# Unmasked residual into the convolution, and a new order of units, spreads and the kernels' chain

### Which function is being tuned?

```python
def _L0_cond_ref(x, condition, weights):
    W = weights[condition]
    return jnp.einsum('bct,bcd->bdt', x, W)
...
def _L0_ffn_ref(x, qweight, weight_scale, weight_zero_point, bias):
    w = _dequantize(qweight, weight_scale, weight_zero_point)   # 6-bit codes
    return jnp.einsum('bsk,nk->bsn', x, w) + bias
...
def _L1_cond_ref(u, length, log_dt, C, log_A_real, A_imag, D):
    mask = (jnp.arange(Lq) < length[:, None]).astype(u.dtype)
    u_m = u * mask[:, None, :]
    kernel = _get_kernel(log_dt, C, log_A_real, A_imag, Lq)
    n = 2 * Lq
    k_f = jnp.fft.rfft(kernel, n=n)
    u_f = jnp.fft.rfft(u_m, n=n)
    y = jnp.fft.irfft(u_f * k_f, n=n)[..., :Lq]      # causal convolution over t
    y = y + u_m * D[:, None]
    return y * mask[:, None, :]
...
def _L1_ffn_ref(x, qweight, lut4, lut8, bias):
    mask = jnp.linalg.norm(x, axis=-1) > 64.0
    y_l = jnp.einsum('bsi,oi->bso', x, dequant_kbit(qweight, lut4, 4))
    y_h = jnp.einsum('bsi,oi->bso', x, dequant_kbit(qweight, lut8, 8))
    return jnp.where(mask[..., None], y_h, y_l) + bias
...
x = x + _L0_ffn_ref(_L0_cond_ref(x, itok_B_0_15, L0_cond_weights), ...)
x = x + _L1_ffn_ref(_L1_cond_ref(x, itok_B_8_3872, ...), ...)     # x: (32, 64, 1024)
```

### What does the change do?

The tensors x1m and mask_in, their constants and the 16 maskings are gone; the convolution reads the residual x1t and waits for x1_ok. The masking of its result by mask_row stays. The predicated copy of the upper half of x1t over the lower (128x2048), which stood before the convolution, stands behind it. The fourth mix (j = 3) stands behind tile 6 in place of 7. The numbers of units, the places of matches, spreads, of the waves' chain, of the bit planes (FOURS_AT), of the copy of the kernels and of the added skip, and of the loads of low words change. X_OUT, the number of strips under way, stays 3. The semaphore masks_ok is renamed factors_ok.

```diff
--- before.py
+++ after.py
@@ -41,28 +41,26 @@
 TILES = [(h, k) for h in range(2) for k in range(KT)]
 NT = len(TILES)
 
-MIX_AFTER = {3: 2, 7: 3}
+MIX_AFTER = {3: 2, 6: 3}
 TURN_AFTER = {5: 2, 7: 3}
-UNITS_UP_TO_TILES = (2, 4, 1, 1, 0)
-UNITS_AFTER_TILE = (0, 0, 1, 0, 2, 1, 0, 1, 0, 2, 0, 2, 1, 5, 1, 2)
-UNITS_IN_CONV = ((1, 0, 2, 0), (1, 0, 1, 1), (0, 0, 2, 0), (0, 0, 1, 2))
-MASKS_AHEAD = (0, 0, 0, 0, 0, 0, 0, 1, 0, 0, 0, 1, 0, 0, 1, 0)
-MASKS_BEHIND = (0, 0, 0, 0, 0, 0, 0, 6, 1, 0, 0, 0, 1, 2, 0, 3)
-ANGLES = (2, 1)
-ROUNDED = ((5, 0), (5, 0), (5, 1))
-DAMPED = (6, 0)
+UNITS_UP_TO_TILES = (2, 1, 2, 2, 1)
+UNITS_AFTER_TILE = (0, 0, 2, 0, 1, 1, 0, 2, 0, 2, 0, 2, 1, 5, 1, 1)
+UNITS_IN_CONV = ((2, 1, 1, 0), (2, 0, 1, 0), (0, 1, 2, 0), (0, 0, 1, 2))
+ANGLES = (4, 1)
+ROUNDED = ((5, 0), (5, 0), (6, 0))
+DAMPED = (7, 1)
 WEIGHTED = (10, 0)
 WAVE_AFTER = 9
 KERNELS_AT = 12
-COPIED_AT = 11
-SKIP_ADDED_AT = 12
+COPIED_AT = 10
+SKIP_ADDED_AT = 11
 FIRST_SPREAD_AT = 5
-LATE = (4, 9, 10)
-MATCH_BEHIND = (0, 0, 2, 2, 0, 0, 0, 0, 0, 2, 2)
-SPREAD_BEHIND = (0, 0, 4, 2, 0, 2, 4, 6, 0, 2, 2)
-FOURS_AT = 2
+LATE = (4, 7)
+MATCH_BEHIND = (0, 0, 0, 2, 0, 0, 2, 2, 0, 0, 4)
+SPREAD_BEHIND = (2, 2, 4, 2, 4, 2, 4, 6, 0, 2, 4)
+FOURS_AT = 1
 STORE_FOURS_AT = 2
-LOW_WORDS_AT = (5, 7)
+LOW_WORDS_AT = (5, 5)
 X_OUT = 3
 RAWS = (0, 2, 1, 3)
 SLOT = (0, 2, 3, 1)
@@ -113,11 +111,9 @@
         "small_all", r_const, [("lpar", 6 * D, F32), ("code_mask", LOW, I32), ("bitsel", 1, I32), ("own_block", GO, F32),
                                ("shift", 1, F32), ("d_skip", D // 4, F32), ("step_no", STEPS, F32),
                                ("cond_all", B, I32), ("set_no", 1, F32)])
-    const_all, (ident, ones, len_bc, tid, chan0, len_row, bias1, half_sel) = packed(
-        "const_all", r_const + 768, [("ident", P, F32), ("ones", P, F32), ("len_bc", B, I32), ("tid", KT, I32),
-                                     ("chan0", 3 * KT, F32), ("len_row", 1, I32), ("bias1", OT, F32),
-                                     ("half_sel", 1, I32)])
-    mask_in = const("mask_in", [P, KT, B], F32)
+    const_all, (ident, ones, chan0, len_row, bias1, half_sel) = packed(
+        "const_all", r_const + 768, [("ident", P, F32), ("ones", P, F32), ("chan0", 3 * KT, F32),
+                                     ("len_row", 1, I32), ("bias1", OT, F32), ("half_sel", 1, I32)])
     len_f = const("len_f", [P, 1], F32)
     norm2 = const("norm2", [P, GROUPS], F32)
     norm_seen = const("norm_seen", [P, 1], F32)
...
@@ -669,7 +664,7 @@
             high_of_h(1)
             store(7)
             sums_of_h(0)
-            act.wait_ge(masks_ok, 1)
+            act.wait_ge(factors_ok, 1)
             zero_points(0)
             zero_points(1)
             act.wait_ge(leaves, 4)
@@ -856,13 +851,13 @@
                     pe.wait_ge(ld_t[TOGETHER * q + i], 16)
                 for j in range(KT):
                     if q == 0:
-                        pe.wait_ge(x1m_ok, KT + 1 + j)
+                        pe.wait_ge(x1_ok, KT + 1 + j)
 
                     for a, b in ((j * P, T // 2), (max(j * P, T // 2), T)):
                         for i in range(TOGETHER):
                             if a < b:
                                 blocks = toep(TOGETHER * q + i)[:, a // P - j:b // P - j, :]
-                                last = mm(banks(0)[32 * i:32 * i + 32, a:b], x1m[:, TOGETHER * q + i, j, :], blocks,
+                                last = mm(banks(0)[32 * i:32 * i + 32, a:b], x1t[:, j, (TOGETHER * q + i) * B:(TOGETHER * q + i + 1) * B], blocks,
                                           start=(j == 0), stop=(b == (j + 1) * P))
                     if j in (1, 3):
                         units(f"conv{q}{'mn'[j // 2]}")
@@ -1143,15 +1138,13 @@
                 dve.drain()
                 fraction(fr2[:], wdt[:], 0.5 / TAU, t1[:]).then_inc(angles_ok, 1)
 
-            def masks_and_zero_points():
+            def factors_of_zero_points():
 
                 dve.wait_ge(ld_const, 16)
-                tt(mask_in[:], tid[:].unsqueeze(2).to_broadcast([P, KT, B]),
-                   len_bc[:].unsqueeze(1).to_broadcast([P, KT, B]), ALU.is_lt)
                 v.tensor_copy(len_f[:], len_row[:])
                 ts(nzs[:], zero0, 32.0, -1.0, ALU.subtract, ALU.mult)
                 dve.drain()
-                tt(nzs[:], nzs[:], scale0, ALU.mult).then_inc(masks_ok, 1)
+                tt(nzs[:], nzs[:], scale0, ALU.mult).then_inc(factors_ok, 1)
 
             def low_of_h(j):
 
@@ -1169,7 +1162,7 @@
             unit(2)
             spread(1)
             rest_of_lut(1, 1)
-            masks_and_zero_points()
+            factors_of_zero_points()
             unit(3)
             unpack(0)
             unit(4)
@@ -1184,25 +1177,6 @@
             low_of_h(1)
             spread(2)
 
-            def masked(m):
-
-                h, k = TILES[m]
-                x = x1t[:, k, :].rearrange("p (d b) -> p d b", b=B)[:, :, h * HB:(h + 1) * HB]
-                tt(x1m[:, :, k, h * HB:(h + 1) * HB], x,
-                   mask_in[:, k, h * HB:(h + 1) * HB].unsqueeze(1).to_broadcast([P, D, HB]), ALU.mult).then_inc(x1m_ok, 1)
-
-            masks_made = [0]
-
-            def masks(count):
-
-                if count:
-                    dve.drain()
-                for m in range(masks_made[0], masks_made[0] + count):
-                    if m == 0:
-                        dve.wait_ge(mix_mm, 3)
-                    masked(m)
-                masks_made[0] += count
-
             def chain(place):
 
                 if place == ANGLES:
@@ -1222,7 +1196,6 @@
                 x = x1t[:, k, :].rearrange("p (d b) -> p b d", b=B)[:, h * HB:(h + 1) * HB, :]
                 stt(x, ps[:, 2 + n % 2, 0:HR].rearrange("p (b d) -> p b d", d=D), scale0[:, k:k + 1], x,
                     ALU.mult, ALU.add).then_inc(x1_ok, 1)
-                masks(MASKS_AHEAD[n])
                 if n in (0, 1):
                     unpack(n + 2)
                 spread_due()
@@ -1237,14 +1210,10 @@
                 if n == SKIP_ADDED_AT:
                     dve.wait_ge(k_cp, 1)
                     tt(kernels[:, :, 0], kernels[:, :, 0], d_skip[:], ALU.add).then_inc(k_ev, 1)
-                masks(MASKS_BEHIND[n])
                 if n == FIRST_SPREAD_AT:
                     matches(DIRECT)
                     dve.drain()
                     spread(DIRECT)
-
-            lower, upper = (x1t[:, i * OT:(i + 1) * OT, :].rearrange("p k r -> p (k r)") for i in range(2))
-            v.copy_predicated(lower, half_sel[:].to_broadcast([P, OT * R]), upper)
 
             dve.wait_ge(ld_iota, 16)
             ts(mask_row[:], mask_row[:], len_f[:], None, ALU.is_lt)
@@ -1266,6 +1235,10 @@
                 tt(xc[1][:, :, q * P:(q + 1) * P], banks(2).rearrange("p (k r) -> p k r", r=P),
                    xc[0][:, :, q * P:(q + 1) * P].bitcast(F32), ALU.subtract).then_inc(xl_ok, 1)
                 units(f"conv{q}b")
+
+            lower, upper = (x1t[:, i * OT:(i + 1) * OT, :].rearrange("p k r -> p (k r)") for i in range(2))
+            v.copy_predicated(lower, half_sel[:].to_broadcast([P, OT * R]), upper)
+
             for o in range(OT):
                 units(f"out{o}0a")
                 units(f"out{o}0b")
...
```

More of the change, by code:

```diff
@@ L162, in x_in @@
         return xin[i][:, half * 512:(half + 1) * 512]
-    x1m = nc.alloc_sbuf_tensor_at("x1m", [P, D, KT, B], F32, offset=r_x)
     yo = [nc.alloc_sbuf_tensor_at(f"yo{i}", [P, R], F32, offset=r_x + 2048 * i) for i in range(2)]
@@ L242, in program @@
     diag_ok, hsum_mm, hsum_ok, xb_ok = (sem(n) for n in ("diag_ok", "hsum_mm", "hsum_ok", "xb_ok"))
-    ffn0, x1_ok, x1m_ok = sem("ffn0"), sem("x1_ok"), sem("x1m_ok")
+    ffn0, x1_ok = sem("ffn0"), sem("x1_ok")
     conv_mm, y_ok, xt_mm, xh_ok, xl_ok = (sem(n) for n in ("conv_mm", "y_ok", "xt_mm", "xh_ok", "xl_ok"))
@@ L251, in program @@
     whi_ok, wlo_ok = sem("whi_ok"), sem("wlo_ok")
-    main1, yo_ok, masks_ok = sem("main1"), sem("yo_ok"), sem("masks_ok")
+    main1, yo_ok, factors_ok = sem("main1"), sem("yo_ok"), sem("factors_ok")
     AFTER = dict(zip(("start", "mix0", "turn0", "mix1", "turn1"), UNITS_UP_TO_TILES))
@@ L1360, in layout @@
     m["const_all"] = side_by_side(
-        np.eye(P, dtype=np.float32), np.ones((P, P), np.float32), np.tile(lengths.reshape(1, B), (P, 1)),
-        (np.arange(KT)[None] * P + (P - 1 - p)[:, None]).astype(np.int32), chan0,
+        np.eye(P, dtype=np.float32), np.ones((P, P), np.float32), chan0,
         np.tile(lengths.reshape(B, 1), (P // B, 1)), f["L1_ffn_bias"][mine].reshape(OT, P).T,
```

### What did one profiled run look like?

How to read it: one execution, slowest core, us unless ns; L and a number is a source line. 1 busy time by engine, 2 the same in 40 slices (tenths; PEclk the granted TensorE clock), 3 DMA queues, 4 the chain that set the end, 5 groups by cost and what they waited for, 6 DMA issues and landing times.

```text
span 259.9 us, 9339 instructions; the slowest of 8 cores (251.7 to 259.9 us)
## 1 busy us (share of the span) xinstructions
PE 224.7 (86%) x4138; PEld 185.3 (71%) x4138; DVE 166.4 (64%) x380; ACT 95.2 (37%) x219; POOL 45.3 (17%) x63
## 2 busy tenths in 40 slices
PE   3648479689996897964959999999999999999995
PEld 3644475587994897964858575658568888888884
DVE  3873985959999999872835984474765694232202
ACT  3625256396445572632103118070247301012000
POOL 1005600032221402110000001600005920007000
PEclk9999777899999999985668999999999999999999
DMA  7999999987632320329989453280200001001011
GB/s 174 301 301 339 285 274 326 316 289 204 164 64 82 92 55 5 67 38 198 135 245 229 173 126 124 59 289 9 63 3 3 3 3 43 3 0 43 0 40 42
DMA packets 19016, 33.83 MB, mean 130 GB/s; under 512 B 1920, under 2 KB 14480, under 8 KB 18848
## 3 DMA queue, kind: packets, MB, share of 16 engines
q1 hardware_dynamic: 12160, 24.49, 32.2%
q10 hardware_dynamic: 6816, 8.75, 13.6%
HBM read 31.06 MB, written 2.17 MB: 128 GB/s over the span
## 4 chain that ended last, share of the span: by engine, by line
PE 56%; DVE 18%; DMA 11%; DVEq 7%; issue 5%; SPq 1%; ACT 1%; POOL 0%; ACTq 0%; POOLq 0%
PE ps L743 18%; PE ps L900 17%; PE ps L865 12%; DMA xin<-in_x 6%; PE ps L830 5%; DVE ps L996 5%; DMA lo_direct<-in_lo 4%; DVE onehot L978 3%; DVEq L995 2%; PE ps L876 2%; DVE x1t L1223 1%; DVE y_sb L1261 1%; PE ps L776 1%; DVE lo_direct L960 1%; DVE front L938 1%
## 5 line engine op out<-in xcount | busy, mean ns | idle before, releaser
L743 PEld LDWEIGHTS ps<-bd,onehot 128*128 128x128 fp8e4 x3072 | 82.7, 98 | 25.8 <-issue 18.0
L743 PE MATMUL ps<-bd,onehot 128*128 128x36 bf16 x3072 | 86.0, 181 | 16.9 <-issue 7.1
L996 DVE COPY_PREDICATED ps<-hi_words,ps 128x384 f32<-128x384 uint8 (+1 forms) x132 | 50.7, 387 | 37.1 <-PE ps L743 29.7
L579 ACT ACTIVATE w<-ps 128x96 f32<-128x96 f32 (+1 forms) x88 | 16.9, 244 | 113.8 <-DVE ps L996 113.5
L900 PE MATMUL ps<-xc,w_hi 128*128 128x512 f32 (+1 forms) x144 | 42.6, 373 | 0.0
L830 PE MATMUL ps<-ht,q_t 128*128 128x256 f32 x256 | 38.0, 308 | 3.0 <-issue 1.6
L830 PEld LDWEIGHTS ps<-ht,q_t 128*128 128x128 f32 x256 | 35.3, 212 | 4.4 <-ACT q_t L546 1.8
L865 PE MATMUL ps<-strips,x1m 128*32 128x512 f32 (+3 forms) x336 | 32.4, 487 | 0.0
L447 POOL TENSOR_TENSOR w_lo<-w,w_hi 128x1024 fp32r<-128x1024 f32 x8 | 19.2, 2431 | 72.9 <-ACT w_hi L605 72.9
L900 PEld LDWEIGHTS ps<-xc,w_hi 128*128 128x128 f32 x144 | 26.1, 189 | 4.4 <-issue 0.2
L900 PE MATMUL ps<-xc,w_lo 128*128 128x512 f32 (+1 forms) x72 | 26.3, 366 | 0.0
(11 more groups left out here) (127 smaller groups left out, 198.6 us busy)
## 6 DMA issues: line engine op xcount, KB each, us to landing
strips<-kpad SPq DMA_DIRECT2D x14, 512.0 KB, 7.7
xin<-in_x SPq DMA_DIRECT2D x8, 512.0 KB, 16.3
w<-in_x SPq DMA_DIRECT2D x8, 512.0 KB, 10.2
q_raw<-in_q SPq DMA_DIRECT2D x4, 768.0 KB, 14.7
lo_direct<-in_lo ACTq DMA_DIRECT2D x2, 960.0 KB, 12.1
lo_words<-in_lo_top ACTq DMA_DIRECT2D x8, 192.0 KB, 4.8
lo_words<-four_dram ACTq DMA_DIRECT2D x8, 192.0 KB, 5.2
hi_words<-in_hi ACTq DMA_DIRECT2D x10, 144.0 KB, 4.8
```

The costliest lines, as they stand in the source:

```text
L579: last = a.activation(w1[:, l, t:t + 2, s], view[:, :, :, leaf], ACT.Copy)
L743: last = mm(ps[:, 4 + 2 * u + i, k * GO * LW:(k + 1) * GO * LW], onehot[c % 2][:, k, t + i, :], bd[c % 2][:, part, k, :], start=(part == 0 ...
L996: last = v.copy_predicated(view[:, :, :, 0:w], masks[:, l].unsqueeze(3).to_broadcast([P, 2, k, w]), view[:, :, :, w:2 * w])
```

### How long did it take before?

| | us |
|---|---|
| time, median of 3 runs | 263.7 (262.2 to 265.03) |
| span of the profiled execution (slowest core, 7) | 259.9 |
| spans of the 8 cores | 251.7 to 259.9 |
| TensorE busy | 224.7 (86%) |
| VectorE busy | 166.4 (64%) |
| ScalarE busy | 95.2 (37%) |
| GpSimd busy | 45.3 (17%) |

### What happened to the run time?

Change in run time: +1.9%.

The changed kernel takes 268.27 us (median of 4 runs, 266.54 to 277.12) where the kernel before takes 263.44 us: a ratio of 1.0194, 95% interval 1.0129 to 1.0258. By the ratio it is slower by 5.1 us; the two medians lie 4.8 us apart. Ratios leave out executions in which the cores of one die ran at a lower granted clock, as in one of these four, and in two of the eight later comparisons this leaves a single time of the kernel, which is then given without an interval.

What follows compares the result with a forecast made beforehand. VectorE was taken to set the pace up to about 115 us, with TensorE behind it. Terms 4.5 + 0.7 + 1 - 2 = 4.2 us, so 263.7 - 4.2 = 259.5 us, range 254.5 to 263.5.

Steps and rivals of the forecast that it cites:

- The maskings: All 16 leave VectorE; nine, before the twelfth tile is through, at about 0.5 us each, gain 4.5 us.
- the stretch that VectorE bounds: From 80 to 115 us: VectorE busy 32.5 us, TensorE 29.3 us, so TensorE can win back at most 5.7 us.
- the earlier mix: Fourth mix one tile earlier hides a copy and its sum behind a tile: 0.7 us gained.
- the later seven maskings: Maskings that run behind a busy TensorE; taking them away was counted as worth nothing.
- The new wait for chunk 5: Its spread, put off until tile 13 is added, leaves TensorE one 1.8 us unit: some 2 us lost.
- I let the gaps stand: Behind 115 us, TensorE's two 3.6 us gaps while strips load, 7.1 us together, stay; if one goes, 256 us.
- the strips earlier: The kernels' chain ends one tile earlier, so strips start some 6 us earlier and the later ones are less packed.
- A clock that stays up: Behind 115 us, where TensorE runs at half clock, a clock up a little longer gains 1 us.
- The other side that was named: Earlier strips cause a third 3.6 us gap; it and the codes' wait bring half clock earlier: 267 us; slower by over 1% 0.12.

Runs made afterwards that it cites:

- the run meant to put the strips back: The changed kernel with the copy of the kernels behind tile 11 and the added skip behind tile 12, as before: 266.73 us, ratio 1.0236.
- the run with four subtractions in a row: The changed kernel with one of the two units behind the convolution's last transposes moved into the last layer: 271.98 us, ratio 1.0384.

### Why was the prediction wrong?

Forecast were 259.5 us and a gain of 4.2 us; measured were 268.27 us and a loss of 5.1 us, 1.94%. The main cause is the new order of the units and spreads, not the unmasked convolution: with all of the order put back, only the maskings gone and the large copy behind the convolution, the kernel took 259.71 us, 0.9905 of the kernel before. The loss of 5.1 us is thus a gain of 2.5 us and a cost of 7.6 us. The sum of the prediction had no term for the two units moved out of the last layer and for the new places of the spreads there, and it let the gaps ahead of the convolution stand as they were; these are the two steps that failed. Of that cost 4.4 us arise behind the tiles (with the units and matches of the convolution and the last layer as before, everything else as changed, the ratio was 1.0025 in place of 1.0194; the traces' means, 114.9 in place of 120.0 us from the convolution's start to the last matmul, put it at 5.1 us), and the other 3.2 us in front of the convolution. Each share carries some 2 us either way by the intervals of its ratios.

**The maskings: right in kind, sized too high.** The prediction took nine maskings of 0.5 us off the stretch that VectorE bounds, 4.5 us, and 0.7 us for the earlier mix. The whole removal was worth 2.5 us when it was made with the old order. Nor did it come where it was forecast: with the old order the matmuls of the kernels came 0.9 us earlier (101.5 in place of 102.4 us, means of the cores of one execution each), and the convolution 2.6 us earlier (134.2 in place of 136.8 us), so most of it came behind the stretch, where the later seven maskings had been counted as nothing. Three of the nine even stood ahead of the 80 us at which the stretch was taken to start. In the changed kernel the matmuls of the kernels come at 102.5 us, with one unit of 1.8 us more done before them. TensorE's wait for the sum of h fell from 1.5 to 0.8 us on the profiled core, but only to 1.1 us on the mean of the cores, 0.4 us in place of the 0.7 us. VectorE did not bound the stretch alone: TensorE was busy 29.3 of 35 us in it before, with waits of several kinds.

**The new wait for chunk 5: right.** A wait of some 2 us was expected, since the codes of chunk 5 (the eight shifts that VectorE makes of them) are spread behind tile 13 and one unit is left to TensorE. The profile gives no cause for the gap ("issue"), but VectorE's timeline does:

```profile
111.46 0.68 DVE L1197 SCALAR_TENSOR_TENSOR x1t<-ps,const_all,x1t 128x256 f32<-128x256 f32 x1 [0.38 <-PE ps L825]
112.05 0.91 DVE L964 TENSOR_SCALAR hi_words<-hi_words,small_all 128x288 int32<-128x288 int32 x1
113.03 1.97 DVE L973 TENSOR_SCALAR onehot<-lo_words 128x768 uint16<-128x768 uint16 x7
114.92 0.35 DVE L975 TENSOR_SCALAR onehot<-lo_words 128x768 uint16<-128x768 uint16 x1
```

The spread ends at 115.3 us, and TensorE goes on at 115.38 us after a gap of 2.21 us. The gap was 2.03 to 2.21 us on all eight cores, stayed at 2.2 us when no strip was loading, and was gone when the spread was put one tile earlier.

**"I let the gaps stand": this step failed in front.** The prediction left TensorE's gaps while the strips load at their old length. The gaps before the convolution went from 4.8 to 9.0 us (means); 2.2 us of the 9.0 are the wait for chunk 5, so those of the strips went from 4.8 to 6.8 us. In every kernel they stand ahead of the same matmuls of the program, numbers 1873, 2001 and 2129 from its start, 128 apart whatever stands between them, units or tiles, and with the weight loads that is 256 instructions. The profile's instruction queue moved 32 packets and 0.52 MB, 16 KB each, for a program of 4138 matmuls, 129 to a packet. When no strip was loaded before tile 14, 257 matmuls ran in one piece on core 4, the gaps fell from 9.0 to 3.0 us with the 2.2 us for chunk 5 in them, and the last tile ended 7.8 us earlier (the time rose all the same, to 270.89 us, as the convolution then waited 8.7 us for its strips). So the strips' loads cause most of the gaps; that what comes late is a block of instructions is read from the counts, and no row shows a block's arrival. The Trainium skill (Runtime: NRT & Kernel Launch, Instruction fetch mechanics) says that instructions are fetched by DMA in blocks of 16 KiB, 256 instructions, mostly hidden; the counts here agree with the size, and the gaps, up to 6 us in the changed kernel, are a case where it is not hidden.

Why they grew is not shown, but the traces say where. Between the kernel before and the changed one the gap ahead of matmul 1873 grew from 1.2 to 3.4 us (means), the one ahead of 2001 only from 3.0 to 3.4 us, and the one ahead of 2129 (0.6 us) went. The first of them goes with where TensorE stands when the first strip is issued. It starts matmul 1745, 128 ahead, 0.5 us before that issue with the old order, at that moment in the kernel before, and 2.8 us behind it in the changed kernel; the gap is 0.5, 1.2 and 3.4 us. In the runs with the chunk-5 wait removed and with the kernels' chain put back late it is 0.6 and 1.2 us behind, and the gap 3.3 and 4.6 us. On these means a gap of over 3 us came wherever the strips were already loading at matmul 1745, and being further behind did not make it longer. The prediction had the strips earlier (by 6 us; by the issue times it was 3.9 us, 111.1 in place of 115.0 us) and took that for harmless or useful. That this is the cause was not tested alone, as the run meant to put the strips back did not move them. With the wait for chunk 5 removed the two long gaps stayed (3.33 and 3.02 us on core 4, 7.3 us together on the mean of the cores), so that wait accounts for its own 2 us and not for them.

**A clock that stays up: the other way.** The prediction counted 1 us for it. Its row of 3.09 us for a tile of 16 matmuls runs over the end of the half clock; a whole tile at half clock took 3.76 us, at full clock 2.15 us. On the two cores shown the granted clock from 115 to 141 us was 0.67 in the changed kernel and 0.62 before, but these two mislead: on the mean of the eight cores it was 0.81 from the kernels' matmuls to the convolution in the changed kernel, 0.86 before and 0.90 with the old order, and over the whole span it fell from 0.952 to 0.939. In the changed kernel it went to half at 112 to 116.5 us on every core, within 1.1 us of the end of the wait for chunk 5. A price of its own is not seen in front: that stretch grew by 1.7 us with one unit of 1.8 us fewer in it, 3.5 us, and the gaps in it by 4.2 us.

**Nothing was said of what lies behind the tiles: the largest miss.** The prediction read no row there and took the two units moved out of the last layer into the convolution for free. VectorE, GpSimd and TensorE of the changed kernel (core 2; the view ends at 216 us, within the last row):

```profile
205.77 6.51 DVE L973 TENSOR_SCALAR onehot<-lo_words 128x768 uint16<-128x768 uint16 x7
...
206.87 4.92 POOL L442 TENSOR_TENSOR w_lo<-w,w_hi 128x1024 fp32r<-128x1024 f32 x2
...
212.47 1.32 DVE L991 COPY_PREDICATED ps<-hi_words,ps 128x384 f32<-128x384 uint8 x3
...
214.36 1.81 PE L738 MATMUL ps<-bd,onehot 128*128 128x36 bf16 x66 [2.21 <-ACT w L574]
```

By the new counts the last chunk is spread between the picks of the two units behind the last transposes. Seven shifts that take 2.0 us elsewhere take 6.5 us there, since GpSimd subtracts at the same time; the second unit's picks start at 212.47 us, ScalarE stores them, and TensorE waits 2.2 us on every core. In the kernels with the old units the spread is slow as well (4.0 us for seven shifts before, 6.2 us with the old order), but TensorE then has units and matmuls that need nothing of it, and waits 0. The seven shifts of the kernel before (core 7):

```profile
207.67 4.00 DVE L978 TENSOR_SCALAR onehot<-lo_words 128x768 uint16<-128x768 uint16 x7
```

With the spread one unit earlier, ahead of GpSimd's work, the seven shifts took 1.97 us and the last layer 55.1 us in place of 57.7 us. The Trainium skill (SBUF — State Buffer, Who interferes with whom) states that a VectorE instruction in one of its two-port modes and GpSimd contend for a shared pair of ports, which the one that comes first holds to its end while the other blocks. No row here shows the mode of these shifts; the run with four subtractions in a row agrees with the blocking, with its last shift at 2.55 us, one subtraction being 2.45 us. The wait brought a second cost: on seven of the eight cores the granted clock fell to half behind it (core 0: 0.72 on the mean of 209 to 215 us), and the last layer took 57.9 to 58.4 us there, against 56.9 us on core 2, where the clock stayed at 1.00. With the old units and matches of the back part, and with the last chunk spread earlier, the clock there stayed at 1.00 on every core. Wait and clock are 3.2 us of the 5.1 us that the traces show behind the tiles. The other 1.9 us lie in the convolution: from its start to the last layer 62.3 us in the changed kernel, against 56.8 + 2 x 1.81 = 60.4 us in the one with the old units and matches, of which 1.0 us are gaps without a cause (1.1 against 0.1 us). The rest of it was not followed.

**The other side that was named** had 267 us from a third gap of 3.6 us and an earlier half clock, for 4 us, brought by it and the wait for the codes. A third gap came, of 2.2 us, and it was that wait itself; the clock was at half for longer (13.6 us on the mean of the cores between the kernels' matmuls and the convolution, 9.6 us before), without a price that is seen there; and the larger part of the loss arose behind the tiles, which it did not name. That the time was near 267 us is in good part luck.

### What carries over to other kernels?

When a change takes work away and moves a schedule at once, forecast the two apart and walk through every stage in which a count changed, to the end of the kernel: here the removal gave 2.5 us and the new order took 7.6 us, more than half of it behind the stages in which the removed work had run. A gap without a recorded cause deserves a count of the instructions ahead of it, in both kernels: a place that stays the same while the work around it moves points to instruction blocks, and large loads are then worth keeping away from the densest run of small instructions, but only as far as their consumer can wait: the one run that held them back here lost 8.7 us at the consumer. A profile of one core can mislead on the clock; the mean of the cores is as quickly read. Before a spread or shift on VectorE is placed, look at what GpSimd does in those microseconds.

### What did the runs show of the hardware that was not expected?

- Gaps of TensorE without a recorded cause stood ahead of the same matmuls (1873, 2001, 2129) in all ten profiled kernels where they came ahead of the convolution, 128 apart (with their weight loads 256 instructions; the instruction queue moved packets of 16 KB), most of them 1 to 6 us while the strips' loads filled the DMA engines; with the strips held back, 0.8 us of them were left on the mean of the cores.
- A 128x768 uint16 shift on VectorE took 0.35 us as a rule and up to 2.55 us beside GpSimd's subtractions of 2.45 us; how much a spread of eight loses hangs on how many subtractions run beside it: it took 2.2 us from start to end with none, 4.3 us in the kernel before with about one, 6.8 us in the changed kernel with two, 11.2 us with four.
- A wait of 2.2 us in TensorE's last layer was followed by half the granted clock on seven of eight cores, for 1.0 to 1.5 us more; a wait of 0.5 us at that stage was not, on any core.
